# Narrow attention rewritten: four heads side by side in the array's rows, operands kept on chip, maxima over pairs of banks

### What is the reference?

```python
def _L0_attn_ref(x, Wq, bq, Wk, bk, Wv, bv, Wo, bo):
    HEAD_NUM = 16
    B, S, D = x.shape
    H = HEAD_NUM
    hd = D // H
    def proj(W, b):
        return (x @ W.T + b).reshape(B, S, H, hd).transpose(0, 2, 1, 3)
    Q, K, V = (proj(Wq, bq), proj(Wk, bk), proj(Wv, bv))
    scale = 1.0 / jnp.sqrt(jnp.float32(hd))
    scores = jnp.einsum('bhqd,bhkd->bhqk', Q, K) * scale
    attn = jax.nn.softmax(scores, axis=-1)
    out = jnp.einsum('bhqk,bhkd->bhqd', attn, V)
    out = out.transpose(0, 2, 1, 3).reshape(B, S, D)
    return out @ Wo.T + bo
...
x = L0_attn_x
x = x + _L0_attn_ref(_layernorm(x, axis=-1), ...)
x = x + _L0_ffn_ref(_layernorm(x, axis=-1), ...)
x = x + _L1_attn_ref(_layernorm(x, axis=-1), ...)   # with rotary positions
...
x = x + _L3_attn_ref(_layernorm(x, axis=-1), ...)   # K is x itself
x = x + _L3_ffn_ref(_layernorm(x, axis=-1), ...)
```

### What was edited?

`attend` keeps the wide form alone; `project`, `attention_core` and `project_out` are no longer used by the narrow attentions. `project_narrow` writes two float16 parts of queries and keys to DRAM, scaled by a power of two that it works out from the norms of the weights. `narrow_attention` takes four heads at a time (a group), one in each quarter of the array's rows: 24 rows for a maximum matmul, 26 for a score (two of the maximum). All queries and keys of all heads stay in SBUF in float16. A unit is one group and 512 queries; it has 16 steps of four tiles, and there are 256 steps. VectorE takes the maximum over two banks (two heads) in one instruction. The outputs stay in SBUF; the sums are inverted and spread through a small DRAM tensor, GpSimd multiplies, and the output product runs inside the attention. No loop is left in a narrow attention: all steps are written out.

```diff
+def narrow_attention(nc, psum, name, xn, x, ident16, q_all, k_all, v_ext, q_dram, k_dram, wv, wo, bo, bv,
+                     inv_dram):
+    G = H // 4
+    UNITS = G * CH
+    STEPS = UNITS * TT
+    LEAD = 4
+    OFF = TT + LEAD
+    PV_LAG = 2
+    SLOTS = 3
+    S_BANK, S_BANKS = 4, 3
+    O_BANK = 7
+    Y_STEP = 18
...
+            load(k_all, k_dram, (0, 1, 0), (0,), every, k_in[0])
+            load(q_all, q_dram, (0, 0, 1), (0, 1, 2, 3), first, q_in[0])
...
+            def put_rows(u):
+                g, c, kt = unit_of(u * TT)
+                sp.wait_ge(ring_taken, entry["turn", u, 0] + 1)
+                at = g * S + c * CW
+                for part in range(2):
+                    sp.dma_start(q_all[24 + part:P:32, at:at + CW],
+                                 max_rows[part * 16:part * 16 + 16, u % 2, :]).then_inc(rows_in, 16)
...
+            def max_pair(p, j0):
+                g, c, i = unit_of(p)
+                qt, kc = i // CH, i % CH
+                n = 2 * p + j0 // 2
+                after(pe, max_taken, n - 1)
+                for j in (j0, j0 + 1):
+                    rows = slice(32 * j, 32 * j + 24)
+                    mm = nc.tensor.matmul(psum[:, 2 * (n % 2) + j - j0, :],
+                                          q_all[rows, g * S + c * CW + qt * P:g * S + c * CW + qt * P + P],
+                                          k_all[rows, g * S + kc * CW:g * S + kc * CW + CW], start=True, stop=True)
+                mm.then_inc(max_ready, 1)
+
+            def claim(key):
+                after(pe, ring_taken, entry[key] - S_BANKS + 1)
+
+            def score(s, j):
+                g, c, kt = unit_of(s)
+                rows = slice(32 * j, 32 * j + 26)
+                claim(("score", s, j))
+                nc.tensor.matmul(psum[:, bank(("score", s, j)), :],
+                                 k_all[rows, g * S + kt * P:g * S + kt * P + P],
+                                 q_all[rows, g * S + c * CW:g * S + c * CW + CW],
+                                 start=True, stop=True).then_inc(ring_ready, 1)
...
+            def pv(s):
+                g, c, kt = unit_of(s)
+                pe.wait_ge(ring_taken, entry["score", s, 3] + 1)
+                if kt == 0:
+                    after(pe, o_copied, s // TT)
+                for j in range(4):
+                    mm = nc.tensor.matmul(psum[32 * j:32 * j + 32, O_BANK, :], v_ext[:, kt, 4 * g + j, :],
+                                          probs[:, 4 * (s % SLOTS) + j, :], start=kt == 0, stop=kt == TT - 1)
+                mm.then_inc(pv_done, 1)
...
+            for p in range(STEPS + OFF + PV_LAG):
+                s = p - OFF
...
+                if p < STEPS:
+                    max_pair(p, 0)
...
+                if 0 <= s < STEPS:
+                    if s % TT == 0:
+                        pe.wait_ge(rows_in, 32 * (s // TT + 1))
+                    score(s, 0)
+                    score(s, 1)
+                if p < STEPS:
+                    max_pair(p, 2)
+                if 0 <= s < STEPS:
+                    score(s, 2)
+                    score(s, 3)
+                if p % TT == 1 and 1 <= p // TT <= UNITS:
+                    turn(p // TT - 1)
+                if Y_STEP < s < STEPS and s % (G * TT) == Y_STEP:
+                    y(s // (G * TT) - 1)
+                if s >= PV_LAG:
+                    pv(s - PV_LAG)
+            y(CH - 1)
...
+            def take_max(p, j0):
+                g, c, i = unit_of(p)
+                n = 2 * p + j0 // 2
+                dve.wait_ge(max_ready, n + 1)
+                nc.vector.tensor_reduce(tile_max[:, (p // TT) % 2, j0:j0 + 2, i // CH, i % CH],
+                                        psum[:, 2 * (n % 2):2 * (n % 2) + 2, :], AX.X, ALU.max).then_inc(max_taken, 1)
...
-            with nc.sbuf_tensor(f"v_all{n}", [P, TT, P], F32) as v_all, \
-                    nc.sbuf_tensor(f"w_v{n}", [P, P], F32) as w_v:
-                project(nc, psum, f"proj{n}", xn, jobs, w_loads, rope, w_v[:, :], a[f"l{n}_wv"], rings)
-                attend(nc, psum, ident, xn, w_v, P, v_all, q_ring, k_res, q_dram, k_dram, o_dram, False,
-                       8 ** -0.5, f"att{n}")
-            project_out(nc, psum, f"out{n}", o_dram, 8, a[f"l{n}_wo"], a[f"l{n}_bo"], a[f"l{n}_bv"],
-                        a["spread_narrow"], x)
+            project_narrow(nc, psum, f"proj{n}", xn, mean_w, wq, wk, bq, bk, turned, rope, q, k,
+                           (k_all, v_ext) if fresh else None)
+            narrow_attention(nc, psum, f"att{n}", xn, x, ident16, q_all, k_all, v_ext, q, k, a[f"l{n}_wv"],
+                             a[f"l{n}_wo"], a[f"l{n}_bo"], a[f"l{n}_bv"],
+                             dram(f"inv{n}", (CH, 4, 4, CW)))
```

More of the change, by code:

```diff
@@ L25 @@
 MAX_UNIT = 2.0 ** 12
-ONE_PAIR = float(np.array([0x3F803F80], np.uint32).view(np.float32)[0])
+HALF_SCALE = 2.0 ** 4
+ROW_UNIT = 2.0 ** 15
+ROW_UNIT_PAIR = float(np.array([0x78007800], np.uint32).view(np.float32)[0])
 def stage_semaphores(nc, ctx, name):
@@ L473, in _ @@
                 sp.wait_ge(sum_stored, H * 16)
[L476 to L532, removed]
@@ new lines, in attend, with load_q, load_k, store_o @@
+def attend(nc, psum, ident, xn, w_v, v_width, v_all, q_ring, k_res, q_dram, k_dram, o_dram, scale, name):
+    order = [("max", 0), ("score", 0), ("score", 1), ("max", 1), ("score", 2), ("score", 3), ("max", 2),
+             ("pv", 0), ("max", 3), ("pv", 2)]
+    cfg = Shape(wide=True, scale=scale, ident=ident, group=4, blocks=2, dtype=F16, v_cols=64, v_dims=64,
+                order=order, max_row0=64, max_scale=1.0 / MAX_UNIT, max_banks=(4, 7, 4, 7), out_bank0=5,
+                out_banks=2, o_rows=64, q_loads=3, k_loads=3)
+    def load_q(sp, h, loaded):
+        at = (h % 4) * (2 * S)
+        rows = bass.ds(h * 64, 64)
+        sp.dma_start(q_ring[:, bass.ds(at, S)], q_dram[:, rows, :]).then_inc(loaded, 16)
+        sp.dma_start(q_ring[0:64, bass.ds(at + S, S)], q_dram[0:1, rows, :]).then_inc(loaded, 16)
+        sp.dma_start(q_ring[64:67, bass.ds(at + S, S)], q_ring[96:99, bass.ds(at + S, S)]).then_inc(loaded, 16)
+    def load_k(sp, g, loaded):
+        at = g * 2 * S
+        rows = slice(g * 64, g * 64 + 64)
+        sp.dma_start(k_res[0:64, at:at + S], k_dram[0, rows, :]).then_inc(loaded, 16)
+        sp.dma_start(k_res[64:128, at:at + S], k_dram[0, rows, :]).then_inc(loaded, 16)
+        sp.dma_start(k_res[0:64, at + S:at + 2 * S], k_dram[1, rows, :]).then_inc(loaded, 16)
+    def store_o(sp, h, c, src):
+        if c is None:
+            return sp.dma_start(o_dram[bass.ds(h, 1), 64, :], src)
+        return sp.dma_start(o_dram[bass.ds(h, 1), 0:64, c * CW:(c + 1) * CW], src)
@@ L1044, in _, with project_narrow, sb, biased @@
                                                ALU.add, ALU.add).then_inc(x_ready, 1)
+def project_narrow(nc, psum, name, xn, mean_w, wq, wk, bq, bk, turned, rope, q_dram, k_dram,
+                   preset=None):
+    with ExitStack() as ctx:
+        def sb(n, shape, dt=F32):
+            return ctx.enter_context(nc.sbuf_tensor(f"{name}_{n}", shape, dt))
+        sem = stage_semaphores(nc, ctx, name)
+        w = sb("w", [P, 2, P])
+        b = sb("b", [P, 2])
+        b_row = sb("b_row", [P, 2, P])
+        squares = sb("squares", [P, 2, P])
+        b_squares = sb("b_squares", [P, 2, P])
+        bounds = sb("bounds", [P, 2, P])
+        bound = sb("bound", [P, 2])
+        ratio = sb("ratio", [P, 1])
+        root = sb("root", [P, 2])
+        unit = sb("unit", [P, 2])
+        factor = sb("factor", [P, 2])
+        value = sb("value", [P, 2 * CH, CW])
+        parts = sb("parts", [P, 2 * CH, 2, CW], F16)
+        w_in = sem("w_in")
+        rows_in = sem("rows_in")
+        squares_ready = sem("squares_ready")
+        norms_ready = sem("norms_ready")
+        ratio_ready = sem("ratio_ready")
+        root_ready = sem("root_ready")
+        step = sem("step")
+        factor_ready = sem("factor_ready")
+        proj_ready = sem("proj_ready")
+        turned_done = sem("turned_done")
+        value_ready = sem("value_ready")
+        high_ready = sem("high_ready")
+        low_ready = sem("low_ready")
+        stored = sem("stored")
+        preset_done = sem("preset_done")
+        loads = [(w[:, 0, :], wq), (w[:, 1, :], wk), (b[:, 0:1], bq), (b[:, 1:2], bk)]
+        if rope is not None:
+            w_turned = sb("w_turned", [P, 2, P])
+            b_turned = sb("b_turned", [P, 2])
+            cos = sb("cos", [P, S])
+            sin = sb("sin", [P, S])
+            by_cos = sb("by_cos", [P, 4, CW])
+            by_sin = sb("by_sin", [P, 4, CW])
+            tables_in = sem("tables_in")
+            loads += [(w_turned[:, 0, :], turned[0]), (w_turned[:, 1, :], turned[1]),
+                      (b_turned[:, 0:1], turned[2]), (b_turned[:, 1:2], turned[3])]
+        NORM_BANK = 4
+        tiles = [(1, c) for c in range(CH)] + [(0, c) for c in range(CH)]
+        block = ctx.enter_context(nc.Block())
```

(124 more changed lines are left out.)

236 lines of the change are left out of this document (225 added, 11 removed).

### What does the profiler show before the change?

The page is one execution under the profiler, slowest core; times in us unless marked ns, Lnnn a source line. Parts: engine busy times, 40 slices in busy tenths (PEclk is TensorE's granted clock), DMA queues, the critical chain, the costliest instruction groups (busy, mean ns, idle before and its releaser), DMA issues. The chain is left out here.

```text
span 5161.7 us, 79464 instructions
## 1 busy us (share of the span) xinstructions
PE 4598.1 (89%) x20664; PEld 1528.4 (30%) x20664; DVE 3657.1 (71%) x5753; ACT 2588.4 (50%) x4706; POOL 1119.1 (22%) x1101
## 2 busy tenths in 40 slices
PE   5999997579999976999999999995489699999777
PEld 2333332223333222333333333331144223333233
DVE  6999994489999827877777777772221699999478
ACT  2777775237777732344444444442033277777544
POOL 1000000010000005344444444453011200000046
PEclk8999998789999988999999999997689899999889
DMA  2000000010000004000000000001020100000021
GB/s 68 5 7 7 7 4 14 27 53 7 7 7 7 2 19 139 18 21 10 21 10 11 21 10 21 4 7 42 41 72 27 57 5 7 7 7 3 14 66 33
DMA packets 73750, 118.06 MB, mean 23 GB/s; under 512 B 18768, under 2 KB 44128, under 8 KB 71584
## 3 DMA queue, kind: packets, MB, share of 16 engines
q1 hardware_dynamic: 71920, 116.01, 7.7%
q10 hardware_dynamic: 1728, 0.79, 0.1%
HBM read 81.23 MB, written 33.16 MB: 22 GB/s over the span
## 5 line engine op out<-in xcount | busy, mean ns | idle before, releaser
L307 DVE TENSOR_REDUCE att_tile_max<-psum 128x1 f32<-128x512 f32 x4096 | 2668.4, 688 | 584.3 <-PE psum L160 576.0
L282 ACT ACTIVATE att_probs<-psum 128x512 f32<-128x512 f32 x3072 | 1581.1, 603 | 627.9 <-PE psum L180 627.7
L160 PE MATMUL psum<-k_res,q_ring 128*128 (+2 forms) x5120 | 1682.7, 386 | 133.7 <-DMA q_ring<-q_ring 86.9
L180 PE MATMUL psum<-q_ring,k_res 128*128 (+2 forms) x5120 | 1431.4, 380 | 4.4 <-DMA q_ring<-att_max_parts 2.8
L195 PE MATMUL psum<-att_probs,att_v_head 128*32 128x512 f32 (+1 forms) x8192 | 1365.5, 608 | 1.7 <-ACT att_probs L282 1.7
L282 ACT ACTIVATE att_probs<-psum,exp_scale 128x512 f32<-128x512 f32 x1024 | 622.5, 687 | 819.3 <-PE psum L180 704.1
L160 PEld LDWEIGHTS psum<-k_res,q_ring 128*128 (+2 forms) x5120 | 456.9, 97 | 1545.5 <-issue 825.0
L298 POOL TENSOR_TENSOR att_sums<-att_sums,att_probs 128x512 f32<-128x512 f32 x448 | 576.4, 1307 | 561.3 <-ACT att_probs L282 560.8
L180 PEld LDWEIGHTS psum<-q_ring,k_res 128*128 (+2 forms) x5120 | 494.0, 98 | 594.3 <-ACT att_probs L282 82.7
L394 POOL TENSOR_TENSOR att_max_parts<-att_max_row,att_scale_row 16x128 bf16<-16x128 f32 (+1 forms) x64 | 29.0, 453 | 1626.3 <-DVE att_max_row L319 1626.3
L195 PEld LDWEIGHTS psum<-att_probs,att_v_head 128*32 128x32 f32 (+1 forms) x8192 | 224.1, 114 | 526.6 <-ACT att_probs L282 379.5
(11 more groups left out here) (288 smaller groups left out, 2163.9 us busy)
## 6 DMA issues: line engine op xcount, KB each, us to landing
moe_gate<-gates_dram SPq DMA_DIRECT2D x64, 256.0 KB
out_o<-o SPq DMA_DIRECT2D x11, 1024.0 KB
q<-proj_parts SPq DMA_DIRECT2D x32, 256.0 KB, 2.2
q_ring<-q SPq DMA_DIRECT2D x16, 512.0 KB
o<-att_out_sb SPq DMA_DIRECT2D x64, 128.0 KB, 2.9
moe_w<-in_l_w SPq DMA_DIRECT2D x24, 256.0 KB, 3.0
q<-proj_parts SPq DMA_DIRECT2D x12, 384.0 KB
k<-proj_parts SPq DMA_DIRECT2D x12, 384.0 KB
```

The source lines that it names most:

```text
L160: mm = nc.tensor.matmul(psum[:, max_bank(c, early), :], q_ring[:, bass.ds((hm % 4) * (cfg.blocks * S) + (j * S + qt * P), P)], k_res[:, ba ...
L180: mm = nc.tensor.matmul(psum[:, c, :], k_res[:, bass.ds((h // cfg.group) * (cfg.blocks * S) + (j * S + kt * P), P)], q_ring[:, bass.ds((h ...
L282: nc.scalar.activation(probs[:, CH * (kt % 2) + c, :], psum[:, c, :], ACT.Exp, scale=cfg.scale).then_inc(exp_done, 1)
L307: nc.vector.reduce_max(tile_max[:, CH * qt + c:CH * qt + c + 1], psum[:, max_bank(c, early), :], AX.X).then_inc(max_taken, 1)
```

### What were the times without the change?

| what | value |
|---|---|
| median of three runs | 5163.9 us (5162.4 to 5168.48) |
| span of the profiled execution | 5161.7 us (its own time: the runs lie within 7 us of it) |
| PE (TensorE) busy | 4598.1 us (89%), 20664 matmul records |
| DVE (VectorE) busy | 3657.1 us (71%), 5753 instructions |
| ACT (ScalarE) busy | 2588.4 us (50%), 4706 instructions |
| POOL (GpSimd) busy | 1119.1 us (22%), 1101 instructions |
| bytes moved by DMA | 118.06 MB |
| DVE reductions for the maxima, all four attentions | 4096 of 688 ns, 2668.4 us busy |
| ACT exponentials, narrow attentions | 3072 of 603 ns, 1581.1 us busy |

### What did the forecast say?

VectorE was to bound each narrow-attention step at 2.4 us, with TensorE at about 1.9; 725 us an attention against 836 saves 333 us over three, and removed presets a few more: 4,830 us, range 4,700 to 5,000.

### What happened to the run time?

Slower: a run takes 17.4% more time than it did.

| what | before | after |
|---|---|---|
| median of four runs (lowest to highest) | 5163.61 us (5162.4 to 5168.48) | 6063.4 us (6045.43 to 6082.98) |
| ratio, 95% interval | | 1.1738 [1.1712, 1.1765] |
| span of the profiled execution | 5161.7 us | 6055.7 us |

The change made the kernel 17% slower. Lines of the page after: each engine's busy time and share, PE and the granted clock in 40 slices, and the instruction fetch.

A forecast was written before the change was run, and what follows sets the result against it.

The forecast's parts named there:

- The sum: Each narrow attention: 256 steps of 2.4 us are 614 us, plus smaller terms, 725 us against 836.
- the strongest way to end slower: Narrow attentions: TensorE, no longer 99% busy, drops to a lower granted clock; 5,900 us; slower in any way had chance 0.07.
- The price: At half speed TensorE's 1.9 us a step becomes 3.8, about 970 us an attention and 5,900 us in all.
- Double buffering: Narrow attention step: alternating bank pairs should close VectorE's 0.25 us idle gap, leaving two reductions, 2.4 us.
- The milder miss: Row groups do not overlap in narrow attentions: step stays near 2.75 us, time near 5,060 us; no chance of its own.
- 112 us of the rest: Per attention: trailing steps 42 us, bubbles about 10, projection, loads and first wait about 40, last sums and output product about 20.
- 725 were forecast: Time of one narrow attention after the change, in us, against 836 before.
- the range predicted: Whole kernel: 4,700 to 5,000 us around a forecast of 4,830 us.

### Why was the prediction wrong?

The main cause: in the three narrow attentions TensorE ran at 1.2 GHz instead of 2.4 for most of the time, so that a step (four score tiles and four maximum tiles) took 4.12 us instead of the 2.83 of the kernel before. The three attentions are the whole loss (893 of 894 us of the profiled spans). The clock stayed down because the matmuls of scores and maxima became 24 and 26 rows deep, where those before the change were 128 rows deep: with the depth alone put back to 128 rows, in an otherwise equal order without overlap, the kernel took 5190.5 us instead of 5937.6.

- **The step that failed.** The sum was 256 steps of 2.4 us an attention, at the full clock. The prediction named the loss of the clock as the strongest way to end slower, priced it at 5,900 us, and put it aside with "I think a TensorE-bound loop would regain the clock". It does not. With all heads computed in the same 24 and 26 rows, TensorE was busy 449.8 of 450 us and the clock stayed at 0.50 for all of them. With the same matmuls in the same order made 128 rows deep the clock was at 1.00 from the first scores on. The loop before the change was at 1.00 too, and its matmuls were 128 rows deep as well, 51 rows of data and the rest filled up with constants; the description of that kernel calls them 51 deep, and the prediction does not ask about depth at all. The shallow matmuls took the full clock away, and they need not overlap to do it. The Trainium skill, TensorE: Matmul & The Clock Gate, Part 1, says "the default state is throttled, and activity releases the throttle." The traces agree as far as deep matmuls go; 450 us of unbroken 24- and 26-row matmuls beside the product with the values did not release it.
- **The price.** 5,900 us was near the 6,063 measured, in part by luck. The price had 3.8 us a step, 1.9 us of TensorE work at half speed. Measured were 3.44 us of work, less than that, and 0.68 us of the wait told next, which the price left out.
- **The second miss: the step at full clock.** Double buffering was to leave VectorE alone as the bound, at 2.4 us. At the full clock the changed kernel's step is 2.61 us. Scores have three banks, four come in one go, and the fourth waits 0.45 us for ScalarE, with the product with the values standing behind it in TensorE's order. With that product put before the fourth score the step was 2.38 us, VectorE's two reductions of 1.22 us (2.36 together).
- **The two misses meet.** After each output product (the heads' outputs times the output weights, eight matmuls of 128 rows) the clock rises, and in the changed order it falls again, 13 us behind the first; there a burst of 20 matmuls of 128 rows, once in each attention at its step 24, held it for 7 us and the kernel took 6104.75 us. With the product moved, the same loop kept the clock once it was up, and with that burst and two added 128-row matmuls in each of the last 20 steps the kernel took 4911.35 us.
- **A slip of the sum.** The milder miss, no overlap and a step of 2.75 us, was put at 5,060 us; by the prediction's own terms (256 steps of 2.75 us and 112 us of the rest, 816 against 836 us an attention) it is about 5,100. It has no part in the outcome.
- **What was right.** Matmuls in different row groups overlap: at half the clock four maxima take 0.40 us to the next start, where one alone takes 0.43. The Trainium skill, TensorE: Matmul & The Clock Gate, section on why this matters for your kernels, says that small contractions sliced into distinct row groups run concurrently; the trace agrees. The reduction over two banks took 1.22 us (1.15 to 1.2 forecast). With the clock held, attention 0 took 755 us against 836 before; 725 were forecast. 4,911 us lies in the range predicted; the kernel as changed does not get there.
- **Rivals that fall.** The unrolled code is not what costs: its fetch is 2.02 MB and 0.1% of the DMA engines' time, and with the clock up VectorE is busy 526 of 550 us of that code.
- **What stays open.** What exactly lets the clock fall. The 0.45 us wait in each step did not do so when two more 24-row matmuls stood in each step (5668.7 us, at 1.00 behind the first output product). With the product moved and the maxima taken one bank at a time (5398.0 us), the clock held for about 100 us through waits of 0.20 to 0.25 us a step and two of 0.59 us, and fell 3 us behind a third of 0.59 us. No depth between 26 and 128 rows was tried. Rows are not all there is to it: the product with the values, 128 rows deep but only 32 columns wide in each of its four tiles, takes 1.94 of the 4.12 us and did not lift the clock.

### What carries over to other kernels?

Making matmuls shallow, so that they can be packed side by side, takes a third of TensorE's work off on paper (2.83 us a step to about 1.9) and can halve its clock; rows filled up with constants, which look like waste, may be what holds it. Before such a change, ask not only what each engine needs in a step but whether the loop that is left will lift the clock, and hold it. Where VectorE or ScalarE binds anyway, a few 128-row matmuls with no use of their own are cheap: 20 of them an attention, at a point where the loop is already full, brought the reordered kernel from 5,215 us (with the same 20 four steps too early) to 4,911 us. Look in a trace for the same instructions at two paces: the stretch at the faster pace gives the step that the change is worth.

### What did the runs show of the hardware?

- The same loop runs at either level of the clock: in the kernel with the product moved it ran 300 us at 0.50 and, behind one 6 us run of 128-row matmuls, 360 us at 1.00.
- TensorE busy for 449.8 of 450 us did not lift the clock when its scores and maxima were 24 and 26 rows deep; two added 128-row matmuls in each step did so by 160 us, early in the loop. In the kernel before, 128-row matmuls with data in 51 rows only ran at 1.00 (120 to 800 us).
- A small lengthening of another engine's work can cost more than itself: with the maxima taken one bank at a time 16 steps took 39.1 us instead of 38.8 at the full clock, and the kernel 183 us more, as the clock fell in between.
- A reduction over two banks of PSUM costs little less than two over one: 2.36 against 2.48 us for four tiles.
